# Node numbers read from PSUM, mixed sums in other banks, and a mask written by two comparisons

## The edit

The node numbers are copied into bank 7 of PSUM at the start of each of the first three layers, and the group comparison of `select` reads them there. The mixed sum leaves bank 7: it goes to bank 6 in the first and third layer and to bank 4 in the second, where TensorE waits at one place for the copy out of bank 4. In the fourth layer the mask of a group is written by two comparisons of four slots, from SBUF, in place of eight of one slot.

```diff
-        cross_sum = ps[:, 7, 0:D]
+        node_no = ps[:, 7, 0:P]
+        cross_sum = [ps[:, bank, 0:D] for bank in (6, 4, 6)]
...
-                wait(act, sem["ne_ready"], g * G + G)
+                wait(act, sem["ne_ready"], g * 2 + 2)
...
-                    nc.tensor.matmul(cross_sum, sel_x[:, :], ring[:, (2 + k) % RG * G, 0:D], start=True,
+                    if layer == 1 and k == 2 and r >= 1:
+                        pe.wait_ge(sem["xT_sbuf"], XS[1] + r)
+                    nc.tensor.matmul(cross_sum[layer], sel_x[:, :], ring[:, (2 + k) % RG * G, 0:D], start=True,
                                      stop=True).then_inc(sem["summed"], 1)
...
-                v.tensor_tensor(into, iota[:, :].rearrange("p (o e) -> p o e", o=1).to_broadcast([P, G, P]),
+                v.tensor_tensor(into, node_no.rearrange("p (o e) -> p o e", o=1).to_broadcast([P, G, P]),
                                 m[:, bass.ds(g * G, G), 1:2].to_broadcast([P, G, P]), ALU.is_equal).then_inc(sem[done], 1)
...
-                    v.tensor_tensor(dst, cross_sum, dst, ALU.add).then_inc(sem["added"], 1)
+                    v.tensor_tensor(dst, cross_sum[layer], dst, ALU.add).then_inc(sem["added"], 1)
...
             def aggregate_all(layer, during):
+                link(v.tensor_copy(node_no, iota[:, :]))
                 select(layer, -1, 2)
...
-                for j in range(G):
-                    lane = meta_dst[:, bass.ds(i * R + (k * G + j), 1), 1:2].rearrange("p o f -> p (o f)")
-                    v.tensor_scalar(other[:, j, :], iota[:, :], lane, None, ALU.not_equal).then_inc(sem["ne_ready"], 1)
+                for j in range(0, G, SB):
+                    lanes = meta_dst[:, bass.ds(i * R + (k * G + j), SB), 1:2]
+                    v.tensor_tensor(other[:, j:j + SB, :], iota[:, :].rearrange("p (o e) -> p o e", o=1).to_broadcast([P, SB, P]),
+                                    lanes.to_broadcast([P, SB, P]), ALU.not_equal).then_inc(sem["ne_ready"], 1)
```

## The program it belongs to

```python
edge_index = jnp.stack([src, dst])
x = _layernorm(x + _L0_gnn_ref(x, edge_index, W, b))          # h = x @ W.T + b; segment_sum(h[col], row)
x = _layernorm(x + _L1_gnn_ref(x, edge_index, ...))           # segment_sum(h[src], dst), then two linear layers, norm
x = _layernorm(x + _L2_gnn_ref(x, src, dst, edge_weight, ...))# segment_sum(w * x[col], row), then linear, batch norm, twice
x = _layernorm(x + _L3_gnn_ref(x, edge_attr_128, edge_index, ...))
# the fourth layer is attention over the edges of each node:
#   e_ij = concat(h[tgt], h[nbr], edge_h) @ a_W + a_b
#   alpha = softmax of e_ij over the edges of one tgt;  out = segment_sum(alpha * h[nbr], tgt)
```

## The kernel as it stood

| what | value |
|---|---|
| median of three runs | 6920.5 us |
| the profiled execution: time, span | 6913.07 us, 6911.3 us |
| busy: GpSimd, TensorE matmul, VectorE, ScalarE | 3940.4, 3743.8, 3578.7, 1414.7 us |
| stretch of the first three layers' sums | 1650 to 5200 us |
| stretch of the fourth layer's attention | 5450 to 6890 us |
| granted TensorE clock, mean | 0.726 |

### Its profile

How to read it: one execution, slowest core, us unless ns; L and a number is a source line. 1 busy time by engine, 2 the same in 40 slices (tenths; PEclk the granted TensorE clock), 3 DMA queues, 4 the chain that set the end, 5 groups by cost and what they waited for, 6 DMA issues and landing times. The chain is left out here.

```text
span 6911.3 us, 70285 instructions
## 1 busy us (share of the span) xinstructions
PE 3743.8 (54%) x13440; PEld 2708.5 (39%) x13440; DVE 3578.7 (52%) x11602; ACT 1414.7 (20%) x4446; POOL 3940.4 (57%) x4035
## 2 busy tenths in 40 slices
PE   5535455642555555455655545555555555555555
PEld 4424333421333333334444433444443444444444
DVE  8354453445444444455555544444445655655566
ACT  1000000000000000000000012222225255555555
POOL 1646556643767667566666646666760355555553
PEclk8767777765666676677777777776777777777777
DMA  3111111111333333233333323333330222222323
GB/s 102 42 29 43 37 37 40 43 32 48 97 96 97 99 97 97 79 92 96 94 91 94 91 70 91 91 92 91 92 90 14 82 81 82 79 82 80 84 80 64
DMA packets 257373, 520.90 MB, mean 75 GB/s; under 512 B 88217, under 2 KB 128621, under 8 KB 257139
## 3 DMA queue, kind: packets, MB, share of 16 engines
q0 software_dynamic: 179984, 423.92, 21.9%
q1 hardware_dynamic: 77155, 94.66, 4.6%
HBM read 483.72 MB, written 34.57 MB: 75 GB/s over the span
## 5 line engine op out<-in xcount | busy, mean ns | idle before, releaser
L633 POOL DMA_INDIRECT ZT<-table,meta_dst x1616 | 1572.8, 973 | 1279.8 <-PE ps L1164 435.8
L1154 PE MATMUL ps<-ZT,xT 128*128 128x256 f32 x4704 | 1642.6, 506 | 1025.2 <-DVE ACC L1745 700.6
L633 POOL DMA_INDIRECT ZT<-table,meta_src x1568 | 1560.7, 995 | 800.0 <-issue 377.9
L1154 PEld LDWEIGHTS ps<-ZT,xT 128*128 128x128 f32 x4704 | 1144.6, 255 | 1515.2 <-issue 671.6
L1745 DVE TENSOR_TENSOR ACC<-ps,ACC 128x256 f32 x2352 | 998.6, 425 | 1288.3 <-issue 514.7
L594 POOL DMA_INDIRECT rec_src<-ZT x800 | 771.9, 965 | 703.8 <-DVE ZT L1667 472.0
L1164 PE MATMUL ps<-ZT,xT 128*128 128x256 f32 x1664 | 599.3, 535 | 504.2 <-ACT xT L906 350.7
L1164 PEld LDWEIGHTS ps<-ZT,xT 128*128 128x128 f32 x1664 | 454.4, 281 | 633.3 <-DVE X L2051 396.0
L1661 DVE SCALAR_TENSOR_TENSOR meta_src<-ps,bc 128x256 f32<-128x256 f32 x800 | 291.6, 421 | 637.1 <-remote 393.3
L1116 PE MATMUL ps<-ewW,xT 128*128 128x256 f32 x1600 | 599.2, 477 | 0.0
L1115 PE MATMUL ps<-bias,ones 128*128 128x256 bf16 x800 | 263.4, 329 | 595.2 <-DVE ZT L1667 310.1
(11 more groups left out here) (412 smaller groups left out, 4351.7 us busy)
## 6 DMA issues: line engine op xcount, KB each, us to landing
ACC<-in_edge_attr SPq DMA_DIRECT2D x200, 240.0 KB
ZT<-table,meta_dst POOLq DMA_INDIRECT x1616
ZT<-table,meta_src POOLq DMA_INDIRECT x1568
rec_src<-ZT POOLq DMA_INDIRECT x800
table<-X SPq DMA_DIRECT2D x98, 128.0 KB
table<-ZT SPq DMA_DIRECT2D x49, 128.5 KB
table<-z SPq DMA_DIRECT2D x12, 512.0 KB
out<-X SPq DMA_DIRECT2D x48, 128.0 KB
```

The costliest lines, as they stand in the source:

```text
L633: pool.indirect_dma_start(ring[:, s % R, 0:width], None, table[layer], bass.IndirectOffsetOnAxis(ap=ids[:, s, 0:1].bitcast(I32), axis=0)). ...
L1154: nc.tensor.matmul(slot_sum(j), sel[:, k % 2, j, :], ring[:, (2 + k) % RG * G + j, 0:D], start=True, stop=True).then_inc(sem["summed"], 1)
```

## Expected

The prediction took GpSimd to bound the first three layers in part, its gathers and pauses filling 2950 of 3550 us. Its terms summed as 6920 - 50 + 5 - 15 = 6860 us, between 6795 and 6920.

## On the chip

New time over old: 1.0273, so slower.

The whole change takes 7102.16 us (median of 8 runs, 7088.89 to 7114.33) against 6914.63 us for the kernel before on the same chip (8 runs, 6900.11 to 6931.86): 1.0273 times as long, 95% interval 1.0258 to 1.0288. That is 187.5 us slower.

The account below looks back on a forecast made before the run.

Parts of the forecast that it names:

- the wait for the transposed copy in the second layer [is] small: Second layer: this wait and the three copies of the node numbers cost an estimated 5 us in all.
- The gathers' excess: First three layers: GpSimd's gathers take 104 us over the median's 2232 us, lengthened beside VectorE's comparison reading two SBUF operands.
- the 50 us: First three layers: gain from the long gathers going, half of 104 us, as GpSimd bounds the stretch in part.
- The fourth layer: Comparisons, two for eight per group: 45 us less VectorE time over 104 groups, gathers perhaps lengthened; 15 us counted as gained.
- The way to the other side that the prediction named: Excess hidden behind VectorE and TensorE; fourth layer's comparisons hold back gathers 0.4 us per group; near 6945 us; slower 0.11.

## Review

### Why the prediction was wrong

The forecast was 6860 us, a gain of 60; the kernel took 7102.2 us.

**What made the kernel slower** is, for four fifths of the loss, one wait: ahead of the mixed sum of the third quarter of each round of the second layer, TensorE waits until ScalarE has copied the transposes out of bank 4. Added alone to the kernel before, this wait took it from 6915.4 to 7065.4 us. With the whole change and only ScalarE's copy moved ahead of the normalization of the preceding pair, the kernel took 6913.3 us, as before. In the profile of the change as it was, TensorE waited for that copy in 21 rounds of the second layer, 195.7 us in all, 9.3 us at a time, though the copy takes 0.57 us; the second layer got 191.5 us longer.

**The step that failed: "the wait for the transposed copy in the second layer [is] small", an estimated 5 us with the three copies of node numbers.** The prediction gives no row for the 5 us. The copy stands on ScalarE behind a normalization that needs VectorE's additions of the quarter just before, so the wait joined two things that had overlapped: VectorE's additions of the second quarter and TensorE's sums of the third. The trace of the kernel before already showed it: in one round the copy began 12.9 us after the end of the transposes (3428.94 to 3441.80), and the mixed sum 0.9 us after it. Over 23 rounds the copy began a median of 8.65 us after the mixed sum, 219.0 us in all. Reading when the awaited instruction starts, and not how long it takes, would have given an estimate of that size.

**The gathers' excess: the mechanism held, its worth did not.** The prediction put 104 us of GpSimd's time down to gathers that begin while the comparison reads two operands from SBUF, and counted half of it as gained. The excess went, 98.7 us of it. Of the 2352 gathers, 288 had begun inside a comparison, and these held 97.6 us of the excess; after the change none that began inside one took over 0.954 us. The Trainium skill says, on the page "SBUF — State Buffer", section "Who interferes with whom", that a VectorE instruction with two SBUF inputs contends with a GpSimd instruction that reads SBUF, and one with at most one SBUF input, outside the two-port modes, does not. The trace agrees, as far as a gather counts as an instruction that reads SBUF: those that began inside a comparison took up to 2.00 us before and up to 0.954 us after. But the 50 us did not come: the first layer took 1138.9 us before and 1138.7 after, the third 1138.2 and 1142.5. GpSimd waited longer for freed slots instead. The gathers of the first layer, by line in that stretch (busy, mean ns, idle ahead of them and what ended it), before and after:

```profile
L633 POOL DMA_INDIRECT ZT<-table,meta_src x779 | 777.4, 998 | 337.6 <-issue 184.7 <-PE ps L1154 77.5 <-remote 66.3
```

```profile
L634 POOL DMA_INDIRECT ZT<-table,meta_src x779 | 739.4, 949 | 383.1 <-issue 180.7 <-PE ps L1157 110.9 <-remote 80.4
```

Busy 38.0 us less, idle 45.5 us more. The prediction took GpSimd to bound the stretch in part because its gathers and pauses filled 2950 of 3550 us, and counted half of the excess as gained. That term came out at nothing: a high share did not mean that data came late. Counting the DMA completions of the first layer in order, 16 to a gather, a group's sums began 25.9 us (median) after its last gather had landed before the change, and 30.0 us after it. This does not mean that gathers cost nothing: with half as many of them the first layer took 777.2 us, by a way that was not found.

**In the second layer** the node numbers in PSUM seem to cost something beside the wait: with its comparison reading SBUF again, the loss was 2.0% and not 2.7%, on another chip. Shorter gathers went with a longer second layer without the long wait too: 1204.2 us with ScalarE's copy moved ahead, and 1218.5 us with half of the rows in each gather, in place of 1182.0, in one profile each. The cause is open; with the wait made short the whole loss was gone. Sharing bank 4 cost nothing measurable: the wait with bank 4 made 2.1%, the wait without it 2.2%.

**The fourth layer** went as said in kind: eight comparisons of 1.66 us became two of 1.29 us, 0.37 us less per group, and gathers grew little (mean 0.957 to 0.966 us). Its groups took 1414.1 us before and 1410.0 after, 4 us less where 15 had been counted. That is not clear of noise: with the old comparisons and the wait alone added they took 1422.1 us.

**The way to the other side that the prediction named** had its first half right, that the gathers' excess is hidden. Its price, held-back gathers in the fourth layer, did not come. Its 6945 us is also no sum of its own terms: 0.4 us in each of 104 groups and the 5 us, added to 6920, make 6967. The kernel did become slower, to which 0.11 had been given, but not by this way. With the wait made short by ScalarE's new order, the change was worth nothing measurable (0.9995 times the kernel before, 0.9972 to 1.0019), and that would have been the better forecast for all the rest.

### What to carry to other kernels

A new wait can cost as much as the distance to the moment when the awaited instruction starts on its own engine, behind all that its program puts ahead of it; read that start in the trace before reusing a bank that needs such a wait. If the wait must be, move the awaited instruction ahead of those that depend on the waiting engines. And an engine's share of busy time does not say what shorter instructions on it are worth: here gathers that were 5% shorter gained nothing, and their rows lay ready long before they were used. How long results lie ready is worth reading beside the share, but it does not settle the matter either: fewer gathers gained much, though the rows lay ready.

### What the runs showed that was not expected

With fewer gathers the other two engines went faster, though they had hardly waited for gathered rows. With half as many gathers the first layer took 777.2 us in place of 1138.9, although in the kernel before a group's rows had lain in SBUF for a median of 25.9 us when their sums began. With half of the rows in each gather, and as many gathers, it took 1140.5 us. VectorE's additions in the first layer, by line, with half of the gathers:

```profile
L1747 DVE TENSOR_TENSOR ACC<-ps,ACC 128x256 f32 x768 | 325.8, 424 | 185.1 <-PE ps L1156 41.7 <-DVE ACC L1747 33.4 <-PE ps L1151 22.8
```

and with all of them, in the kernel before:

```profile
L1745 DVE TENSOR_TENSOR ACC<-ps,ACC 128x256 f32 x768 | 326.1, 425 | 441.0 <-issue 188.8 <-remote 103.6 <-PE ps L1154 52.8
```

TensorE's sums of the first layer, before and with half of the gathers, waited for landing rows 2.8 and 3.5 us in all (its mixed sums 26.2 and 25.3):

```profile
L1154 PE MATMUL ps<-ZT,xT 128*128 128x256 f32 x1547 | 573.4, 527 | 410.0 <-DVE ACC L1745 267.7 <-issue 135.6 <-DMA ZT<-table,meta_src 2.8
L1156 PE MATMUL ps<-ZT,xT 128*128 128x256 f32 x1549 | 492.7, 463 | 191.8 <-DVE ACC L1747 157.1 <-issue 22.2 <-DMA ZT<-table,meta_src 3.5
```

An addition takes the same time, 0.42 us; the idle time ahead of them fell from 441.0 to 185.1 us, most of it where the profile names no releaser or a remote one. TensorE's mean granted clock there was 0.68 before and 0.86 with half of the gathers, between its levels of 1.2 and 2.4 GHz (0.5 and 1), and it was idle less; whether the lower clock is a cause or an effect cannot be told here. Whether a gather holds up the handover between TensorE and VectorE, and by what, was not found. The two kernels with fewer rows or gathers were timed once each, on different chips, and the second leaves old rows in the sums and has half as many of GpSimd's waits as well.
